# Quantised attention of a four-layer kernel: probabilities turned by one transposing DMA a tile, and mixed three tiles later

**Profiler page.** The page is one execution under the profiler, slowest core; times in us unless marked ns, Lnnn a source line. Parts: engine busy times, 40 slices in busy tenths (PEclk is TensorE's granted clock), DMA queues, the critical chain, the costliest instruction groups (busy, mean ns, idle before and its releaser), DMA issues. The chain is left out here.

```text
span 3171.7 us, 60373 instructions
## 1 busy us (share of the span) xinstructions
PE 2618.4 (83%) x21276; PEld 1375.3 (43%) x21276; DVE 2435.7 (77%) x4734; ACT 1941.8 (61%) x2827; POOL 608.7 (19%) x544
## 2 busy tenths in 40 slices
PE   4868999787699999999999669979798758759973
PEld 3434444343365665656566334434211234235542
DVE  5747667666799999999999469964499677975547
ACT  2555433234499999999999355532477457925541
POOL 4432000022201001010010514532123330030013
PEclk8987999988899999999999889989899879959996
DMA  4442431110000000000000020020233010042101
GB/s 156 143 167 91 155 114 66 56 55 17 21 7 14 7 13 9 7 15 7 8 8 0 17 93 1 1 97 1 61 76 80 21 54 1 1 123 52 42 8 56
DMA packets 65738, 152.21 MB, mean 48 GB/s; under 512 B 11712, under 2 KB 19920, under 8 KB 63760
## 3 DMA queue, kind: packets, MB, share of 16 engines
q1 hardware_dynamic: 62752, 140.43, 14.8%
q0 software_dynamic: 2800, 9.18, 0.9%
HBM read 93.61 MB, written 24.38 MB: 37 GB/s over the span
## 5 line engine op out<-in xcount | busy, mean ns | idle before, releaser
L1759 DVE TENSOR_REDUCE s_top<-ps 128x1 f32<-128x512 f32 x1024 | 657.7, 685 | 30.3 <-PE ps L1654 30.1
L1728 ACT ACTIVATE s_prob<-ps,s_shift,m_sq 128x1024 int16<-128x1024 f32 x512 | 614.7, 1201 | 30.4 <-DVE s_shift L1767 30.4
L1654 PE MATMUL ps<-s_ks,s_qs 128*128 128x512 f16 x1024 | 352.7, 386 | 61.0 <-issue 14.4
L1659 PEld LDWEIGHTS ps<-ident,s_prob 128*128 128x128 f16 x4096 | 272.9, 98 | 123.3 <-DVE m_o L1777 52.3
L1659 PE MATMUL ps<-ident,s_prob 128*128 128x128 f16 x4096 | 314.6, 220 | 0.7 <-ACT s_prob L1728 0.5
L1647 PE MATMUL ps<-s_ks,s_qs 128*128 128x512 f16 x1024 | 307.5, 382 | 0.8 <-ACT s_prob L1728 0.5
L1734 ACT ACTIVATE s_probT<-ps 128x1024 f16<-128x1024 int16 x256 | 261.9, 1023 | 6.3 <-PE ps L1659 5.7
L1008 PE MATMUL ps<-m_hT,m_w 128*128 128x512 f16 x1024 | 232.3, 382 | 1.8 <-PEq L105 1.8
L2583 DVE TENSOR_SCALAR s_prob<-ps,s_cap 128x1024 f32<-128x1024 f32 x128 | 158.4, 1271 | 27.7 <-PE ps L2488 27.6
L1772 DVE CAST s_probT<-ps 128x1024 f16<-128x1024 int16 x256 | 174.6, 682 | 4.5 <-PE ps L1659 4.5
L3225 DVE TENSOR_REDUCE s_ntop<-ps 128x1 f32<-128x512 f32 (+3 forms) x256 | 107.5, 484 | 86.5 <-PE ps L3085 86.5
(11 more groups left out here) (434 smaller groups left out, 5601.6 us busy)
## 6 DMA issues: line engine op xcount, KB each, us to landing
s_qs<-m_qT SPq DMA_DIRECT2D x144, 128.0 KB, 2.5
s_ks<-m_kT SPq DMA_DIRECT2D x96, 128.0 KB, 2.4
numbers<-s_numbers SPq DMA_DIRECT2D x21, 512.0 KB, 2.7
s_slabs<-numbers SPq DMA_DIRECT2D x21, 512.0 KB, 4.2
m_ks<-context_parts SPq DMA_DIRECT2D x12, 512.0 KB, 7.6
expert_rows<-s_y SPq DMA_DIRECT2D x19, 256.0 KB, 2.0
s_rows_in<-in_ctx SPq DMA_DIRECT2D x16, 256.0 KB, 2.9
x_sb<-in_L_ffn_W_up SPq DMA_DIRECT2D x4, 1024.0 KB, 6.7
```

Source lines behind the costliest of these rows:

```text
L1654: pe.matmul(quarter_at(q), qs[:, hb, bass.ds(t * P, P)], ks[:, hb, cols(q, 512)], start=True, stop=True).then_inc(s.top_scored, 1)
L1659: j = pe.transpose(turned(half, F16)[:, cols(m, P)], prob[:, u, cols(8 * half + m, P)].bitcast(F16), k.ident[:])
L1728: act.activation(prob[:, u, cols(half, HALF)], pair(half).rearrange("p m n -> p (m n)"), ACT.Exp, bias=shift[:, u:u + 1], scale=sq[:, bass ...
L1759: dve.tensor_reduce(top4[:, u, q:q + 1], quarter_at(q), AX.X, ALU.max).then_inc(s.top_read, 1)
```

**Old kernel.**

| what | before |
|---|---|
| median of 3 runs | 3178.86 us |
| the profiled execution's own time | 3173.64 us |
| its span | 3171.7 us |
| TensorE busy, share of the span | 2618.4 us, 83% |
| VectorE busy | 2435.7 us, 77% |
| ScalarE busy | 1941.8 us, 61% |
| turning transposes, first and last start | 855.0 and 1754.9 us |
| the stretch 1300 to 1600 us: busy PE, DVE, ACT | 282.46, 288.92, 290.64 us |
| the same stretch: granted TensorE clock, share of the DMA engines | 0.99, 0.04 (1000 to 1300) and 0.05 (1300 to 1600) |

**Reference program.**

```python
q, k, v = _fq_sym(q, -1), _fq_sym(k, -1), _fq_sym(v, 2)     # rounded to -127..127, times a scale
attn = jnp.einsum('bhqd,bhkd->bhqk', q, k)
attn = jax.nn.softmax(attn.astype(jnp.float32), axis=-1)
attn = _fq_unsigned(attn, axis=-1)                          # rounded to 0..255, times (row maximum / 255)
out = jnp.einsum('bhqk,bhkd->bhqd', attn, v)
```

**Change tried.** One DMA a tile, issued by SyncE, turns the 128x2048 two-byte numbers from SBUF to SBUF, 512 KB. The sixteen transposes on TensorE, the cast on VectorE and the copy on ScalarE are gone, with the semaphores that ordered them. What arrives are the bits of the int16 read as float16, which is the number times 2^-24, so the evacuation multiplies by 2^24. The values are mixed three tiles later instead of one, out of the same three buffers, and VectorE evacuates four tiles behind. The quarters for the maxima go round three banks of PSUM in place of two, and the mixing's output has a bank of its own. The loads of queries and keys by head now stand in SyncE's queue between the turning DMAs.

```diff
     R = 3
     NT = H * T
     HEADS = H // R * R
-    assert T % R == H % R == 1 and (NT - 4) % (2 * R) == 0
...
         loaded = (s.loaded0, s.loaded1, s.loaded2)
+        turned = (s.turned0, s.turned1, s.turned2)
         qs = s.sb("qs", [P, R, N], F16)
         ks = s.sb("ks", [P, R, N], F16)
         prob = s.sb("prob", [P, R, N], I16)
...
-        def quarter_at(q):
-
-            return k.ps[:, 4 + q % 2, :]
-
-        def turned(half, dt):
-
-            return k.ps[:, 6 + half, :].bitcast(dt)
+        def quarter_at(u, q):
+
+            return k.ps[:, 4 + (u + q) % 3, :]
 
         output = k.ps[:, 7, 0:HD]
...
         def _(sp):
-            for head in range(H):
+            def load(head):
                 c, a, b = head // 4, head % 4, head % R
-                if head >= R:
-                    sp.wait_ge(s.scored, 2 * T * (head - R + 1))
                 for l in range(2):
                     sp.dma_start(qs[cols(l, HD), b, :], qT[cols(a, HD), c, :]).then_inc(loaded[b], 16)
                     sp.dma_start(ks[cols(l, HD), b, :], kT[cols(a, HD), l, c, :]).then_inc(loaded[b], 16)
+
+            for head in range(R):
+                load(head)
+            for n in range(NT):
+                sp.wait_ge(s.exp_ready, 2 * n + 2)
+                if n >= R:
+                    sp.wait_ge(s.mixed, n - R + 1)
+                sp.dma_start_transpose(probT[:, n % R, :, :], prob[:, n % R, :].bitcast(F16)).then_inc(turned[n % R], 16)
+                head = n // T + R - 1
+                if n >= T and n % T == R and head < H:
+                    sp.wait_ge(s.scored, 2 * T * (head - R + 1))
+                    load(head)
 
         @s.block.gpsimd
...
-            def score_for_top(n, quarters, hb, t):
+            def score_for_top(n, u, quarters, hb, t):
                 for q in quarters:
                     pe.wait_ge(s.top_read, 4 * n + q + 1)
-                    pe.matmul(quarter_at(q), qs[:, hb, bass.ds(t * P, P)], ks[:, hb, cols(q, 512)],
+                    pe.matmul(quarter_at(u, q), qs[:, hb, bass.ds(t * P, P)], ks[:, hb, cols(q, 512)],
                               start=True, stop=True).then_inc(s.top_scored, 1)
 
-            def turn(u, half):
-                for m in range(8):
-                    j = pe.transpose(turned(half, F16)[:, cols(m, P)],
-                                     prob[:, u, cols(8 * half + m, P)].bitcast(F16), k.ident[:])
-                j.then_inc(s.turned, 1)
-
-            def mix(n, u, hb):
-                pe.wait_ge(s.half0_copied, n + 2)
-                pe.wait_ge(s.half1_copied, n + 1)
+            def mix(n, slot_turns, u, hb):
+                pe.wait_ge(turned[u], 16 * slot_turns)
+                pe.wait_ge(s.evacuated, n + 1)
                 for m in range(T):
                     j = pe.matmul(output, probT[:, u, m, :], hv[:, hb, m, :],
                                   start=(m == 0), stop=(m == T - 1))
@@ -1671,53 +1672,61 @@
             def tile(n, u, next1, next2, mix_before=None):
 
                 if next2 is not None:
-                    score_for_top(n + 2, (0, 1), *next2)
+                    score_for_top(n + 2, (u + 2) % R, (0, 1), *next2)
                 pe.wait_ge(s.exp_ready, 2 * n + 1)
                 if next1 is not None:
                     score(0, *next1)
-                pe.wait_ge(s.half0_copied, n + 1)
-                turn(u, 0)
                 if mix_before is not None:
                     mix(*mix_before)
                 if next2 is not None:
-                    score_for_top(n + 2, (2, 3), *next2)
+                    score_for_top(n + 2, (u + 2) % R, (2, 3), *next2)
                 pe.wait_ge(s.exp_ready, 2 * n + 2)
                 if next1 is not None:
                     score(1, *next1)
-                pe.wait_ge(s.evacuated, n + 1)
-                turn(u, 1)
-
-            def head_from_tile_1(head, hb, next_loads, last):
+
...
                     for v in range(R):
-                        t, u = R * i + v, (hb + v) % R
-                        tile(T * head + t + 1, (u + 1) % R, (hb, t + 2), (hb, t + 3), (T * head + t, u, hb))
-                for t in range(T - R, T):
+                        t, u = R * i + R + v, (hb + v) % R
+                        tile(T * head + t, u, (hb, t + 1), (hb, t + 2),
...
-            def copy(n, u):
-                act.wait_ge(s.turned, 2 * n + 2)
-                act.activation(probT[:, u, 8:16, :].rearrange("p m n -> p (m n)"), turned(1, I16),
-                               ACT.Copy).then_inc(s.half1_copied, 1)
-
-            def tile(n, u, first):
+            def tile(n, u, slot_turns):
+                if slot_turns is not None:
+                    act.wait_ge(turned[u], 16 * slot_turns)
                 act.wait_ge(s.shift_ready, n + 1)
                 exp(n, u, 0)
-                if not first:
-                    copy(n - 1, (u - 1) % R)
                 exp(n, u, 1)
 
-            tile(0, 0, True)
-            for n in range(1, 1 + R):
-                tile(n, n % R, False)
+            for n in range(1 + R):
+                tile(n, n % R, n // R if n >= R else None)
             with act.Fori(0, (NT - 1 - R) // (2 * R)) as i:
                 for a in range(2 * R):
-                    tile(2 * R * i + a + 1 + R, (a + 1) % R, False)
-            copy(NT - 1, 0)
+                    n = a + 1 + R
+                    tile(2 * R * i + n, n % R, 2 * i + n // R)
...
             def top_of(n, u):
-                dve.wait_ge(s.top_read, 4 * n + 4 + 2)
+                dve.wait_ge(s.top_read, 4 * n + 4 + 3)
                 v.later(dve.tensor_reduce(ntop[:], top4[:, u, :], AX.X, ALU.max, negate=True))
 
             def shift_of(n, u):
...
-            def copy(n, u):
-                dve.wait_ge(s.turned, 2 * n + 1)
-                dve.tensor_copy(probT[:, u, 0:8, :].rearrange("p m n -> p (m n)"), turned(0, I16)
-                                ).then_inc(s.half0_copied, 1)
-
             def evacuate(n):
                 dve.wait_ge(s.mixed, n + 1)
-                dve.tensor_copy(o[:].rearrange("p h t d -> p (h t) d")[:, bass.ds(n, 1), :],
-                                output.unsqueeze(1)).then_inc(s.evacuated, 1)
+                dve.tensor_scalar(o[:].rearrange("p h t d -> p (h t) d")[:, bass.ds(n, 1), :], output.unsqueeze(1),
+                                  2.0 ** 24, None, ALU.mult).then_inc(s.evacuated, 1)
 
             def tile(n, u, first=False, more=2):
 
+                if not first:
+                    evacuate(n - R - 1)
                 if more:
                     top_of(n + 1, (u + 1) % R)
                 if more == 2:
                     tops(n + 2, (u + 2) % R, (0, 1))
                 if more:
                     shift_of(n + 1, (u + 1) % R)
-                copy(n, u)
-                if not first:
-                    evacuate(n - 1)
                 if more == 2:
                     tops(n + 2, (u + 2) % R, (2, 3))
 
...
             top_of(0, 0)
             shift_of(0, 0)
             tops(1, 1, range(4))
-            tile(0, 0, first=True)
-            tile(1, 1)
-            with v.loop((NT - 4) // (2 * R), 2 * R) as i:
+            for n in range(8):
+                tile(n, n % R, first=(n <= R))
+            with v.loop((NT - 10) // (2 * R), 2 * R) as i:
                 for a in range(2 * R):
-                    tile(2 * R * i + a + 2, (a + 2) % R)
+                    tile(2 * R * i + a + 8, (a + 8) % R)
             tile(NT - 2, (NT - 2) % R, more=1)
             tile(NT - 1, (NT - 1) % R, more=0)
-            evacuate(NT - 1)
+            for n in range(NT - R - 1, NT):
+                evacuate(n)
 
```

More of the change, by code:

```diff
@@ L1577, in attention_quantised @@
     HEADS = H // R * R
-    assert T % R == H % R == 1 and (NT - 4) % (2 * R) == 0
+    assert T % R == H % R == 1 and (NT - 4) % (2 * R) == 0 and (NT - 10) % (2 * R) == 0
     with stage(k, "loaded0", "loaded1", "loaded2", "padded", "scored", "shift_ready", "exp_ready", "vsteps", "psteps",
                "top_scored", "top_read",
-               "values_ready", "turned", "half0_copied", "half1_copied", "mixed", "evacuated") as s:
+               "values_ready", "turned0", "turned1", "turned2", "mixed", "evacuated") as s:
         loaded = (s.loaded0, s.loaded1, s.loaded2)
+        turned = (s.turned0, s.turned1, s.turned2)
         qs = s.sb("qs", [P, R, N], F16)
@@ L1686, in tile, with head_from_tile_3, turns @@
                     score(1, *next1)
-                pe.wait_ge(s.evacuated, n + 1)
-                turn(u, 1)
-            def head_from_tile_1(head, hb, next_loads, last):
+            def head_from_tile_3(j, hb, last):
                 nb = (hb + 1) % R
-                with pe.Fori(0, T // R - 1) as i:
+                head = R * j + hb
+                first = T * hb
+                def turns(t):
+                    return (first + t) // R + 1 + T * j
+                with pe.Fori(0, (T - R - 4) // R) as i:
                     for v in range(R):
```

(39 more changed lines are left out.)

**After the run.** The edit saved 3.7% of the run time.

The changed kernel takes 3055.99 us (median of 4 runs, 3053.55 to 3060.08), the kernel before 3178.11 us beside it. The ratio is 0.9626, with a 95% interval of 0.9611 to 0.9640; by the two medians it is 122 us less.

The account below looks back on a forecast made before the run. VectorE and ScalarE were taken to share the bound at 3.45 us a tile, VectorE setting the pace afterwards; 151 us less gave 3028 us, some 25 us of DMA cost put the likeliest time at 3050 us, range 3015 to 3330.

Parts of the forecast that it names:

- VectorE sets the pace after, at 2.86 us a tile: Quantised attention's 256 tiles: without the cast VectorE needs 3.45 - 0.59 = 2.86 us a tile, if the DMA keeps up.
- The gain is the cast's 0.59 us a tile and nothing else on VectorE: On VectorE the removed cast saves 0.59 us a tile; nothing replaces it, the evacuation only gains a multiplication.
- ScalarE follows with 2.5 us a tile: On ScalarE, without the copy, two exponentials at a pitch of about 1.23 us remain, 2.5 us a tile.
- The sum of 151 us less: Over the attention's 256 tiles, 0.59 us less each makes 151 us less, which gives 3028 us.
- some us: Around the attention's tile loop, filling and draining three more tiles was said to cost some us.
- The DMA costs somewhat more than VectorE's pace on some tiles: The turning DMA, the uncertain term, exceeds VectorE's pace on some tiles: 0.1 us a tile, some 25 us in all.
- The slack of the buffers: With three buffers, turning may lag about two tiles, some 5.7 us, without being felt.
- A third bank for the maxima: In the quantised attention, a third bank for the maxima may close small gaps; no size was given.
- The way to a slower kernel: Turning DMAs without overlap, at least 4.2 us each: 0.75 us more a tile, 192 us, 3371 us; slower by over 0.2%: 0.31.

**Why the prediction was right, and which terms were off.**

The main cause of the 122 us is that the cast left VectorE and the copy left ScalarE together: the undisturbed interval between tiles fell from 3.45 to 2.84 us. The chip then showed each removal to be necessary. With a cast of that size put back on VectorE alone the tile took 3.35 us and the kernel 3146.3 us (90 more than the changed one); with a copy put back on ScalarE alone it took 3.27 us and 3144.6 us (89 more). TensorE lost sixteen transposes a tile as well, and no run put these back: from 1300 to 1600 us before it was busy for 282.5 us over 85 tiles, by an estimate 3.3 us a tile (its busy times are modelled), so their removal was most likely needed too.

Two words are used below. A restart is the long interval each time TensorE's outer loop of three heads starts its next round; a hitch is any other interval that is clearly longer than the undisturbed one.

- **VectorE sets the pace after, at 2.86 us a tile: right.** Measured 2.84 us. With only half of each tile turned, and the DMA engines at a share of 0.57 instead of 1.04, the pace stayed at 2.84 us.
- **The gain is the cast's 0.59 us a tile and nothing else on VectorE: right in sum, not in its parts.** The cast was worth 0.59 us: with it put back a tile takes 3.35 us, and without it 2.76 where VectorE has no gap. The prediction left out two more terms, which nearly cancel, and that is luck. The new order gains 0.10 us: the evacuation now stands between the last maxima and the operation that needs them, 1.19 us in place of 1.31 us for the same two maxima and what waited behind them. And 0.08 us is lost, since VectorE waits 0.17 us for TensorE's scores in about every second tile. Both are read from the timelines and were not isolated by a run.
- **ScalarE follows with 2.5 us a tile: right.** It is not the bound: it spends 78.9 us of the 600 us from 1000 to 1600 waiting for VectorE's shift, the number that the exponential of a tile needs.
- **The sum of 151 us less: the pace gave 156, and 34 were given back.** From first to last evacuation, 255 x 0.61 = 156 us are gained. What goes beyond the undisturbed intervals, hitches and restarts, grew from 17.4 to 46.4 us, 29 us lost. Mixing three tiles later costs 5 us at the start, 14.0 us from the first exponential to the first evacuation in place of 8.8; the prediction had said "some us". That leaves 122 us.
- **The DMA costs somewhat more than VectorE's pace on some tiles, 0.1 us a tile or 25 us in all: right in size, but a guess.** No row stood behind the 0.1 us, and that the cost falls behind the loads of each head was not foreseen. Turning only half of each tile made the kernel 32 us faster, about 27 in hitches and 4.5 in shorter restarts. The slack of the buffers, which the prediction put at 5.7 us, covers a normal landing of 4.5 us, but not the late ones of up to 8.0 us.
- **A third bank for the maxima may close small gaps: it closed none that shows.** With two banks the kernel took 3053.6 us against 3056.0, and the intervals of the two ratios overlap.
- **The way to a slower kernel, turning DMAs that follow one another without overlap at 4.2 us, to 3371 us: did not come.** They land after 4.5 us but are issued every 2.84 us, so they overlap. (3371 us lay outside the stated range, which ended at 3330.) Yet the DMAs were nearer to a bound than the sum said. With VectorE relieved of most of a fourth maximum, about 0.5 us a tile, the kernel gained only 26 us: calm intervals went to about 2.6 us in the mean, and those above 3.4 us, restarts left out, from 17 to 40. None of its stretches of 20 us from 880 to 1600 us has more than 206 GB/s. By an estimate from this, 512 KB a tile and the loads of the heads take 2.7 us a tile, 0.1 to 0.2 us less than VectorE. What bound the calm 2.6 us, ScalarE or the turning, was not separated.

The hitch of a head doesn't come from SyncE's issuing of the loads: with the head's loads issued by GpSimd, and SyncE left with the turning alone, it grew from at most 4.9 us to as much as 7.3 us, and the kernel took 3077.2 us. That the two compete on the DMA engines is the likely reading. It fits the run with half of each tile turned, in which the hitches behind the loads were gone.

On the rate, turning 256 KB less let a DMA land after 3.0 us instead of 4.5, which is 262,144 bytes in 1.5 us, 175 GB/s (218 by the shortest landings, 3.0 and 4.2 us). The means of 181 to 191 GB/s over 300 us, at shares of 1.04 to 1.10, are partly what the kernels asked for; the most in any of the 20 us stretches read, in the changed kernel and with the fourth maximum shortened, was 206. The Trainium skill, page "Advanced Engine Details and Errata", section "X-Bar Transpose (TRN2)", calls transposing DMAs as fast as regular ones and expects 350 to 400 GB/s; by an estimate from its lower figure a tile would take 1.5 us. Here even the highest measured rate is below that figure by a factor of 1.7, and the measurement decides: at the page's rate the full turning would, by this estimate, ask about as little of the DMA engines as half of it did here, where the hitches were gone. The turning adds 134 MB in 532,480 packets, all under 512 bytes (from 11,712 in the kernel before to 544,192), about 2,080 a tile and 252 bytes each.

**What to carry to other kernels.**

When several engines are nearly full, count the relief of each: here either of the two old operations, put back alone, cost about 90 of the 122 us. Before handing a recurring step to the DMA engines, compare its bytes a period with their rate under load, not only its landing with the slack of the buffers: 512 KB every 2.84 us ask for 185 GB/s where no stretch of 20 us passed 206, and each rarer load shows as a hitch. An independent operation between a result and its user on one engine may be worth something: here the timelines show 0.1 us a tile for it, not isolated by a run.

**What the runs showed of the hardware that was not expected.**

- Turning 512 KB of two-byte elements from SBUF to SBUF lands after 4.5 us in the median, and 256 KB after 3.0. The rate over 300 us was 181 to 191 GB/s, and no stretch of 20 us passed 206, also where VectorE had 0.5 us less to do a tile.
- Plain loads issued on a second queue beside a stream of turning DMAs delayed the stream more than the same loads in the stream's own queue: ScalarE's wait was 4.23 us in place of 2.25 in the stretches shown.
- Each time TensorE's outer loop starts again there is a stall that nothing in the profile releases ("issue"), 3.62 us before and 5.25 after where it was read. It made intervals of 6.9 to 8.1 us before, 8.6 to 8.9 us with the turning DMAs, 7.3 to 7.9 us with half of them. The rate of the DMAs alone doesn't set it: at the same 162 to 164 GB/s it was 7.2 to 7.7 us with the cast put back on VectorE and 8.9 to 9.1 with the copy put back on ScalarE. In the 5 us behind the stall the granted clock was 0.51 in the changed kernel and 0.66 in the kernel before, then 1.00 again, so a part of these intervals is TensorE at 1.2 GHz. What it waits for stays open.
